# Tap planes in an image warp, a router applied to x, three half tiles per expert list, and one more wait per gathered image

**Trace summary.** How to read it: one execution, slowest core, us unless ns; L and a number is a source line. 1 busy time by engine, 2 the same in 40 slices (tenths; PEclk the granted TensorE clock), 3 DMA queues, 4 the chain that set the end, 5 groups by cost and what they waited for, 6 DMA issues and landing times. The chain is left out here.

```text
span 2767.6 us, 51201 instructions
## 1 busy us (share of the span) xinstructions
PE 2192.0 (79%) x12308; PEld 1686.1 (61%) x12308; DVE 1941.7 (70%) x7924; ACT 1702.3 (62%) x2791; POOL 982.5 (36%) x1092
## 2 busy tenths in 40 slices
...
GB/s 152 218 145 65 96 117 124 126 103 154 92 149 116 119 151 149 132 135 142 139 138 125 141 152 138 165 143 163 139 143 156 148 133 162 169 149 173 144 115 55
DMA packets 293876, 378.58 MB, mean 137 GB/s; under 512 B 127138, under 2 KB 236615, under 8 KB 278604
## 3 DMA queue, kind: packets, MB, share of 16 engines
...
## 5 line engine op out<-in xcount | busy, mean ns | idle before, releaser
L1159 POOL DMA_INDIRECT w_win<-in_windows,w_idx x512 | 521.7, 1019 | 716.2 <-DMA w_win<-in_windows,w_idx 523.8
L832 DVE TENSOR_TENSOR w_prod<-w_win,w_hat 128x36 f32<-128x36 f32 x4096 | 521.7, 196 | 289.2 <-issue 276.1
L1537 PE MATMUL bank<-moe_w,moe_hidden_T 128*128 x2688 | 673.4, 392 | 24.0 <-DVE moe_y L1032 18.4
L1521 PE MATMUL bank<-moe_xT,moe_w_tile 128*128 128x256 f32 (+1 forms) x3008 | 670.8, 367 | 8.4 <-ACT moe_xT L1318 8.2
L1521 PEld LDWEIGHTS bank<-moe_xT,moe_w_tile 128*128 128x128 f32 x3008 | 534.5, 196 | 87.4 <-ACT moe_xT L1318 12.9
L1537 PEld LDWEIGHTS bank<-moe_w,moe_hidden_T 128*128 128x128 f32 x2688 | 500.3, 195 | 112.2 <-issue 48.2
L1335 ACT ACTIVATE moe_hidden_T<-bank,moe_b 128x256 f32<-128x256 f32 (+1 forms) x752 | 296.0, 447 | 183.4 <-PE bank L1521 181.2
L1335 ACT ACT_TABLE_LOAD x145 | 186.0, 1283 | 73.5 <-PE bank L1521 71.5
L1193 POOL DMA_INDIRECT moe_y_back<-moe_out_sorted,rows_back x128 | 127.7, 998 | 275.2 <-DVE rows_back L1042 109.2
L1179 POOL DMA_INDIRECT moe_in_sorted<-c,rows x128 | 135.8, 1061 | 240.0 <-DVE rows L971 79.6
L1415 PE MATMUL bank<-L_w_ternary,q1T_front 128*128 128x512 fp8e4 x256 | 87.9, 429 | 101.5 <-DVE hidden_front L880 96.2
...
## 6 DMA issues: line engine op xcount, KB each, us to landing
...
L_cond_W<-in_L_cond_W SPq DMA_DIRECT2D x128, 256.0 KB
adapters<-in_adapter SPq DMA_DIRECT2D x128, 192.5 KB
...
gamma_beta<-in_gamma_beta SPq DMA_DIRECT2D x128, 128.0 KB
w_win<-in_windows,w_idx POOLq DMA_INDIRECT x512
...
```

The source lines that it names most:

```text
L832: ins = v.tensor_tensor(out3, win, hy, ALU.mult)
L1159: gp.indirect_dma_start(out=V[:, g_ * WLEN:(g_ + 1) * WLEN], out_offset=None, in_=t["windows"], in_offset=bass.IndirectOffsetOnAxis(ap=idx ...
L1521: last = te.matmul((H0, H1)[r % 2][:, (f % FPU) * TILE:(f % FPU) * TILE + width(n)], W1[n % 3][:, d * F + f * P:d * F + (f + 1) * P], XT[: ...
L1537: last = te.matmul(Y[:, u * D:(u + 1) * D], hT[:, (f % (2 * FPU)) * TILE + u * P:(f % (2 * FPU)) * TILE + (u + 1) * P], ap(moe2, weight + ...
```

**Timings so far.**

| | before |
|---|---|
| median of 3 runs | 2774.11 us (2765.09 to 2783.08) |
| the profiled execution: time, span | 2769.53 us, 2767.6 us |
| PE busy, of the span | 2192.0 us (79%) |
| DVE busy | 1941.7 us (70%) |
| ACT busy | 1702.3 us (62%) |
| POOL busy | 982.5 us (36%) |
| POOL waiting for a window to land (L1159) | 523.8 us in 242 waits |
| PE, second expert product (L1537) | 673.4 us in 2688 matmuls |
| DVE, the norm's scale and shift (L1077, L1083, L1084) | 36.4 + 22.1 + 22.1 us |
| DVE, one scalar_tensor_tensor of 256 columns (L1052) | 480 ns |

**Computes.**

```python
# layer 0, the warp of image X (64 x 256)
out = gather(iy0i, ix0i)*(wy0*wx0) + gather(iy0i, ix1i)*(wy0*wx1) + gather(iy1i, ix0i)*(wy1*wx0) + gather(iy1i, ix1i)*(wy1*wx1)
# layer 1, pooling and router
pooled = jnp.einsum('bjl,bld->bjd', p, hidden) / cnt[..., None]
logits = xf @ wr + br                       # xf: the pooled tokens
topk_vals, topk_idx = jax.lax.top_k(logits, 2)
h = gelu(jnp.einsum('nd,edh->enh', xf, w1) + b1)   # four experts, 256 -> 1024 -> 256
y = jnp.einsum('enh,ehd->end', h, w2) + b2
# layer 2, the norm of the adapter
return normed * gamma[language_ids][:, None, :] + beta[language_ids][:, None, :]
```

**Modification.** It does seven things. (1) The warp's weights, products and column sums lie in planes by tap, instead of three taps side by side; the final reduction over three is two adds for each pair of images. (2) The router's weights are multiplied with x before the pooling, and the pooling is applied to the four columns that result; the transposed pooled tokens and their copy are gone. (3) The last three tiles of each block are of 128 rows, and the plan splits a list's tile in two if the lists need it. (4) The norm's scale and shift are four operations of 256 columns, the first of them ahead of the wait for the inverse root. (5) The first gather of an image also waits until the image before it has landed whole. (6) The constants and buffers follow. (7) The order strings of all engines are written anew.

```diff
-    return P if TFIRST[TBLOCK[n] + 1] - n <= 2 else TILE
+    return P if TFIRST[TBLOCK[n] + 1] - n <= HALVES else TILE        # HALVES = EXP - 1 = 3
...
-                        hy = ap(H, HY + (a * PX + k) * NG * TAP, [[TAP, NG], [0, TAP], [1, TAP]])
-                        out3 = ap(M, k * NG * TAP * TAP, [[TAP * TAP, NG], [TAP, TAP], [1, TAP]])
+                        hy = ap(H, HY + (a * PX + k) * NG, [[1, NG], [0, TAP], [QPX, TAP]])
+                        out3 = ap(M, k * NG, [[1, NG], [IPX, TAP], [IPX * TAP, TAP]])
                         ins = v.tensor_tensor(out3, win, hy, ALU.mult)
...
-                    col = C[:, (a % 2) * IPX * TAP:(a % 2 + 1) * IPX * TAP]
-                    row = lambda k: ap(M, k, [[TAP, IPX * TAP]])
+                    col = ap(C, (a % 2) * IPX, [[2 * IPX, TAP], [1, IPX]])
+                    row = lambda k: ap(M, k * IPX * TAP, [[IPX, TAP], [1, IPX]])
...
-                        both = C[:, :]
-                        hx = ap(H, (a - 1) * IPX * TAP, [[1, 2 * IPX * TAP]])
+                        both = ap(C, 0, [[2 * IPX, TAP], [1, 2 * IPX]])
+                        hx = ap(H, (a - 1) * IPX, [[QPX, TAP], [1, 2 * IPX]])
                         yield from ch.spaced(v.tensor_tensor(both, both, hx, ALU.mult))
+                        yield from ch.spaced(v.tensor_tensor(C[:, 0:2 * IPX], C[:, 0:2 * IPX], C[:, 2 * IPX:4 * IPX], ALU.add))
...
-                        for b in (0, 1):
-                            o = ap(W, (a - 1 + b) * IPX, [[NG * GI, GJ], [1, GI], [GI, NG]])
-                            v.tensor_reduce(o, ap(C, b * IPX * TAP, [[GI * NG * TAP, GJ], [NG * TAP, GI], [TAP, NG], [1, TAP]]),
-                                            AX.X, ALU.add).then_inc(E["part"], 1)
+                        o = ap(W, (a - 1) * IPX, [[NG * GI, 2 * GJ], [1, GI], [GI, NG]])
+                        term = lambda off: ap(C, off, [[GI * NG, 2 * GJ], [NG, GI], [1, NG]])
+                        v.tensor_tensor(o, term(0), term(4 * IPX), ALU.add).then_inc(E["part"], 2)
...
+                split = col(PL_S, 1)
+                yield from ch.spaced(v.tensor_scalar(split, col(PL_IN + EXP - 1, 1), float(TILES - HALVES), None, ALU.is_gt))
...
+                dve.wait_ge(E["b_yv"], q + 1)
+                dve.wait_ge(E["gb2"], 16 * QI * (q + 1))
+                for u in range(TT):
+                    cu = CB[:, u * D:(u + 1) * D]
+                    ins = v.scalar_tensor_tensor(cu, cu, mv[:, 2 * u:2 * u + 1], GB2[:, 2 * u * D:(2 * u + 1) * D],
+                                                 ALU.subtract, ALU.mult)
+                yield from ch.spaced(ins)
                 dve.wait_ge(E["b_pow"], q + 1)
...
-                yield from ch.spaced(v.tensor_tensor(tile3(CB[:, :]), tile3(CB[:, :]), gam, ALU.mult))
-                v.tensor_tensor(tile3(CB[:, :]), tile3(CB[:, :]), bet, ALU.add).then_inc(E["b_ln"], 1)
+                for u in range(TT):
+                    cu = CB[:, u * D:(u + 1) * D]
+                    ins = v.scalar_tensor_tensor(cu, cu, mv[:, 2 * TT + u:2 * TT + u + 1],
+                                                 GB2[:, (2 * u + 1) * D:(2 * u + 2) * D], ALU.mult, ALU.add)
+                ins.then_inc(E["b_ln"], 1)
...
                         if g_ == a * NG:
                             after(pool, E["part"], QI * (q - 1) + a + 1)
+                            after(pool, s_win[(a - 1) % QI], 16 * NG * (q + (a > 0)))
...
-                    tap = lambda k: ap(H, k + half * QPX // 2 * TAP, [[QPX * TAP, 2], [TAP, QPX // 2]])
+                    tap = lambda k: ap(H, k * QPX + half * QPX // 2, [[QPX * TAP, 2], [1, QPX // 2]])
...
+                s.copy(XR[:, :], A1[:, QT:QT + TT * EXP]).then_inc(E["a_xr"], 1)
...
-                act.wait_ge(E["a_cp"], q + 1)
-                s.copy(C1T[:, :], A1[:, :]).then_inc(E["a_cT"], 1)
...
+                for u in range(TT):
+                    for d in range(NDB):
+                        last = te.matmul(A1[:, QT + u * EXP:QT + (u + 1) * EXP], XTA[:, d * QT + u * P:d * QT + (u + 1) * P],
+                                         router[:, d * EXP:(d + 1) * EXP], start=(d == 0), stop=(d == NDB - 1))
                 last.then_inc(E["a_att"], 1)
...
-                for d in range(NDB):
-                    for u in range(TT):
-                        last = te.matmul(A1[:, d * QT + u * P:d * QT + (u + 1) * P], X[:, u * D + d * P:u * D + (d + 1) * P],
-                                         ET[:, u * P:(u + 1) * P], start=True, stop=True)
-                last.then_inc(E["a_cp"], 1)
...
-                for u in range(TT):
-                    for d in range(NDB):
-                        last = te.matmul(A1[:, u * EXP:(u + 1) * EXP], C1T[:, d * QT + u * P:d * QT + (u + 1) * P],
-                                         router[:, d * EXP:(d + 1) * EXP], start=(d == 0), stop=(d == NDB - 1))
+                for u in range(TT):
+                    last = te.matmul(A1[:, u * EXP:(u + 1) * EXP], ET[:, u * P:(u + 1) * P], XR[:, u * EXP:(u + 1) * EXP],
+                                     start=True, stop=True)
                 last.then_inc(E["a_lg"], 1)
```

More of the change, by code:

```diff
@@ L57 @@
 VIRT = 2 * EXP
+HALVES = EXP - 1
 XLO, YLO = -WX, -WY
@@ L73 @@
 C_STEP, C_SCALE = C_LOW8 + VIRT * VIRT, C_LOW8 + VIRT * VIRT + VIRT
-C_TILE, C_BASE = C_SCALE + 3, C_SCALE + 3 + max(NTILE)
+C_TILE, C_LATE = C_SCALE + 3, C_SCALE + 3 + max(NTILE)
+C_BASE = C_LATE + max(NTILE)
 CCONST = C_BASE + NBK * (EXP + 1)
@@ L108 @@
     "vector":
[L109 to L137, removed]
@@ L138 @@
-        "lllbbrlellllbblbbbbllllelblllllbberlllllellblllbeblbbblblllllbebrllllbblbbbbllllebllllllbblrellllbblbbbbllllbell"
-        "llllbblrellllblbebbblblllelbllllllbblrllllbbbllllbbblblllllbbllllllbbblblllbblblllllllllllllllll",
-    "gpsimd":
[L141 to L148, removed]
@@ L149 @@
-    "scalar":
[L150 to L163, removed]
@@ L183 @@
-    "sync":
-        "ggmzzzzxxcrrgrrgrrobbmgxrrgrrobgmrrgxwwwlrrloglmrrgywxwlywlrryolmgwyxrrglwywlywrrlyomglwyxrrgwlywlrroybgmlwrrgyx"
-        "clyrroymgyxrrgwwwsbbcrrllogrrglmwyxwlrryosmglwbbrrgyxwlcyrrlwoygmwrrglsxcybblyrroygmxrrgywwwsblrrloglmrrgywxbwlc"
-        "yrrowlgymrrglwxysbbwlcrryogwlmrrgyxswlbbyrroclgwymrrglxwywlsyrrlywbogwlmrrgyxwlybrrlwcyogmwrrglxylwsbbyrrcogwlmr"
-        "rgywxlysrrlwbobcgyrrlgmxywwywlyrrlosgbbrrlgmwcyxwlyrrogwlsmrrgybbxclwyrrwlosgybbmrrlgwcyxrrlwyogswrrlgmybbxclwyw"
-        "rlrywolygmrrgswxlbbcywlrryogwlmrrygscxbwblyrrlwygosrrlmgwbbycxwlyrroglwmrrsgxybbclwylwrrywgosylrrbbclwmgyxwlrrgo"
-        "ysmbrrblwcygxwlrryoswmlbbycrrwxlyrrswlcybblrrwywlsbybclywwylowlsmybwlboycwlywlysbblcywwlysbblyclwwywlysbbclwylwy"
-        "sbblcywwlysbblcyyysbbcsbbcss",
+        "ccwwwwwwwwwwwwwwwwwwwwwwwwwwwwwwwwcwwfwfwfwffwwffwfwfwfwffwfwwwfwfwfwfwffwwwwfwwwwwwwawawaaawwwawacawfawfawfafaf"
@@ new lines @@
+        "aaaaaaaaaaaafrwfwwwfwfwfwffwwffwfwfwfffwwwwwfwwwwwwwwwawawwfwfacawawfffaaaafawawaaawawafawawawawawafpafpafpffwpw"
+        "pwpwpfpwpwpwpfpppppfffwwwwffwwwwwfcwwwwfwfawwfaffaaawwwwfwaewawfwwaafafafawwwwfffwawwaaaaaafaaaaaefwwwwfwfffwwww"
+        "fwwwwcwfwwffeffaawwwwfwawawfwwafefwwwwfffwawwaafaaaaafeaaaaaaawwwwfwfawfaffwaawewppppppwwwwfwpcfwwfpefpfpfpppppp"
+        "aafwwwwfwawawawwfffffwfwwwfwabwwfabfafraaffaaawwwwfwawawawawaababababaabewwfwfwfcffwawwabbbfaraawwwfwalwfwfalwff"
+        "fawwalbfwefwawawaaawfawfwalfabfafwwwwalwafwabwabaawbwellwwwwfafwfafwfwclbalaawfwawwefwalwafwfawfwffawfawafawawal"
@@ new lines @@
+        "awalefawafwlaflawaffaapwpwpwplpwpwpepwfpwplpwpppwpwpwwcwfafwfaffwlelalalafwfwwwalfwfawfaffwawwfaaaalfwfwfwfffawa"
+        "lawabawawbalralawefaawwwwlwbwbwbwbwawawwcfwfbfwffawlalaellwfwwfawalafawfabfffwawaalfwwawfawawawalfawfalwfawlffal"
+        "aawewfwwbwlwbwrwwwawawwcwlwwlflaflafafwfefawawfawalawabfaawfbfwffabwawafawfawawawfawfaefaawwlfbfwwwwfwbwlwlwllww"
+        "wawawcefawafbafwffwlaafawawafawaawfefwffflawalwalwawawafawawafaaepwpfpwpflpfwpwwpffpwpwpwpepwpfpwplpwwwwwwawawcw"
+        "wlalfalfaflfbfbwwwwlwrwfawawwabfabalwfawfaawfffwblfwbawwabefawfawfawffawfawalbawaawllwwwfwwwcwelwwfffffawawfwwfa"
@@ new lines @@
+        "walawfwflbfffwwwfalwalefawawfawfabfaawfwwfawawawarwawawawabawfaalbwbwbewflfbfaffalwlcalwawawfwflbwwwfawfawfffale"
+        "alawfalwaalwwfalawawawawfawfawfawffawaalwewwwfwwwlwlblwlabawwrcawawawwafalafwafweafafwaablblabwalbalfabawawafala"
+        "waapwpwpfpbplpfwplpfffwplwpleplpfpwpwpfpwwflfwfwwwffwwlwelwlwlfwwwcwwwwleawawwflfwflflawlawawwwefflwfawawawafawf"
+        "awwflffaawlflwlwwfwwebfbflffrwfwwlawawawawawabawwbfbfbfawbfawffaawewcwbbwbfwwwwwlflalwlfafrwfffwwwabawabwlbwfebb"
+        "wflawlawlflafbfawawawlffaawwwwwlwwlflflawefawfalfafwawawawawawaalcwfwlwflwlwflfwfwwafffeawwflwabawabwfrwfawfawaw"
@@ new lines @@
+        "fflawlawlawlaabwbwbwweafalababafawafwafwafaalfwlwlclbwwwwlfwwwewlafawwwflafwalfffwalwlfbwbawafarwafawafwaafwelww"
```

(86 more changed lines are left out.)

32 lines of the change are left out of this document (4 added, 28 removed).

**After the run.** The edit cost 0.53% of the run time.

The changed kernel takes 2785.91 us (median of 30 runs, 2771.51 to 2800.99) against 2772.27 us before, a ratio of 1.0053 with a 95% interval of 1.004 to 1.0066. So it is slower by about half a per cent. The profiled execution has a span of 2784.9 us.

A forecast was written before the change was run, and what follows sets the result against it. PE and DVE were taken to share the limit, PE alone in the last fifth. Savings of about 80 us on DVE and 103 on PE were discounted to 75, giving 2698 us, range 2630 to 2775.

The forecast's parts named there:

- strongest way to slower: POOL: each of 128 images' first gathers waits 2.2 us for a landing, 277 us; if half reached the products, 2838 us.
- two grounds: Against the wait's cost: DVE's small products wait for issue, hardly ever for a window; POOL is busy 172 of 400 us.
- second ground: DVE's 4096 small warp products wait for issue (276 us over the span) and hardly ever for a window.
- the prediction's own rival: Half of POOL's 277 us of added waits reaches DVE's products: plus 139, 2838 us; chance 0.12 for slower overall.
- Row sums in planes: DVE, warp: 256 plane sums at about 530 ns, against 694 with taps side by side, save 42 us.
- Two adds for the reductions: DVE, warp: two reductions of 548 ns become two adds of about 400 each, saving 19 us.
- The norm: DVE: the norm goes from 80.6 us to 128 operations of 480 ns, 61 us, saving 19.
- Half tiles: PE, experts: a half tile saves 3.3 us in its first product, 4.0 in its second; ten tiles, 73 us.
- Router on x: PE, router: transposed pooling (38.5 us) goes, leaving some 8 us of narrow matmuls; 30 us saved.

**Why the prediction was wrong.**

The main cause of the measured outcome is the added wait: the first gather of an image also waits until the image before it has landed whole. With that one line taken out, the rest of the change takes 2680.6 us, 3.2% under the kernel before; with it the whole takes 2785.9 us. So the wait costs 105 us in the changed kernel by the medians (102 by the ratios to the kernel before, 1.0053 and 0.9685) and turns a gain of some 87 us into a loss of 14. The same line put alone into the kernel before costs 54 us (2821.6 us).

**The step that failed.** The prediction named the wait as its strongest way to slower, priced it at 128 landings of 2.2 us, 277 us of POOL time, and then put it at nothing in its sum (2774 less 75 us) on two grounds. The first was that POOL was busy only 172 of 400 us. But busy time leaves out the time in which an engine that issues in order stands at its own DMAs' landings, and in that time it can do nothing else. Counted for 800 to 2000 us of the kernel before, POOL was busy 516 us, stood 318 at landings (windows 250, rows to and from the experts 33 and 35) and lost 121 to issue ahead of gathers: 955 of 1200 us, 80%, where the busy share said 43%. In the changed kernel the same sum is 546 + 541 + 58, or 1145 of 1200 us, 95%, where the busy share says 45%. POOL had become the pace-setter while its busy share hardly moved.

The second ground was that the warp's products, DVE's 4096 small multiplications, wait for issue and hardly ever for a window. For the kernel before this was nearly right: the view of lines calls 276 us of idle time ahead of them "issue", in 163 stretches of up to 20 us, and the view by tile of the same trace puts 65 us of it, in 9 waits, down to windows. What failed was to carry it over to the changed kernel. There the windows' part became 208 us in 39 waits, without the added wait 148, and with no waits among gathers 68; the view of lines still calls all of it "issue", 372 us. Stretches of one to three us add up to 183 to 191 us in each of these four kernels; what they are was not tried. The prediction also priced only one victim, the products. The others are the inverse roots behind the gathers in POOL's program, short operations that turn statistics of a layer into the scale that DVE needs next: DVE's waits for them rose from 18 to 160 us, and were 94 in the changed kernel without the added wait.

**The size of the wait was right.** POOL's time at window landings rose by 253 us from the kernel without the line to the kernel with it (650 to 903), in 108 more waits; 277 had been estimated for 128. What was wrong was that all of it could be hidden; the prediction's own rival, half of it, would have been 139 us, and 105 were measured. The waits of DVE are of that size: from the changed kernel without the line to the one with it, those for roots grew by 66 us and those of the products for windows by 60, about 125 together for 105 us of time. From the kernel before to the same with the line, they grew by 37 and 13 us, 50 together for 54 us of time. POOL's own standing time says less: 353 us were added in the kernel before for a cost of 54, and 253 in the changed kernel for 105. Without the line POOL stood idle at the roots 174 of 1200 us in the kernel before and 35 in the changed one, so the changed kernel had less idle time to take the wait in.

The Trainium skill, "DMA: Bandwidth & Descriptors", section "Anatomy of one DMA — SWDGE (gpsimd) path", gives a DMA issued from this engine a fixed cost of about 2.0 us, most of it the time until the last byte is confirmed as landed. The trace is near it in what POOL stands behind its own instruction of 1.04 us, 902.9 us in 403 waits or 2.24 us each; the whole way of a window from issue to landing is longer, 3.3 us (median).

**The gain of the rest came out near the forecast, for partly other reasons.** 75 us were forecast, a discount by judgement from some 80 on DVE and 103 on PE, and 87 were measured without the wait. The terms were off, so that the two are close is in part luck. By busy time in the changed kernel, and in brackets in the one without the added wait:
- Row sums in planes: 42 us forecast, with 694 ns taken for both sums where one took 679; 694 and 679 ns became 561 and 557 ns, 33 us saved (34). The Trainium skill, "VectorE: DVE Perf Modes", section "The TRN2 errata — SBUF-src ops pay a fixed extra latency per instruction", gives (N+151)/0.96 ns for an f32 add of N columns, found exact at 512 and 2048. For 384 columns an estimate by it is 557 ns, and the trace agrees.
- Two adds for the reductions: 19 us forecast; 64.7 us of busy time became 26.8 + 40.0, nothing saved (nothing). The add that also permutes its output took 625 ns, the plain one of the same size 419.
- The norm: 19 us forecast from a 480 ns operation; the first half took 527 ns, the second 813, and 80.6 us became 80.7, nothing saved (75.9, 5 saved).
- Half tiles: 73 us forecast; the two expert products went from 1344.2 to 1305.0 us of busy time, 39 saved (54), while the mean matmul of the second product grew from 392 to 400 ns at a lower mean clock, 0.874 against 0.899 (398 ns at 0.891). The 160 matmuls fewer saved 20 us (25), not 40.
- Router on x: 30 us forecast; 71.6 us became 55.8, so 16 saved (16). A product of four columns took 250 to 269 ns, not much less than the 298 of the pooling product of 128 columns that went.

The busy times of DVE's groups, added up, fell only from 2081 to 2057 us, yet DVE's own busy time, in which overlapping instructions count once, fell by 135: the rest is more overlap of neighbouring instructions, and what brought it was not tried. How the 87 us divide between shorter rows and the new order was not tried.
